# Expert tables gathered by indirect DMA in float32 in place of one-hot products

### What does this kernel compute?

```python
def kmoe(x_flat, W_router, A, B, scale, bias, d_in1, d_in2, d_out1, d_out2, top_k):
    logits = x_flat @ W_router.T                 # 64 experts
    vals, idx = jax.lax.top_k(logits, top_k)     # top_k = 2
    probs = jax.nn.softmax(vals, axis=-1)
    xs = x_flat.reshape(-1, d_in1, d_in2)
    Ag = A[idx]
    Bg = B[idx]
    Y = jnp.einsum('nkoi,nij,nkpj->nkop', Ag, xs, Bg)
    out = jnp.einsum('nkop,nk->nop', Y, probs).reshape(-1, d_out1 * d_out2)
    return out * scale + bias
...
h = kmoe(x_flat, W_up, A_up, B_up, ..., 32, 32, 64, 64, 2)
h = jax.nn.gelu(h, approximate=False)
y = kmoe(h, W_down, A_down, B_down, ..., 64, 64, 32, 32, 2)
```

### Which lines change?

The split and the one-hot products go. The two chosen experts of each row, and the probabilities times the scale, are moved to the partitions where their rows are needed by small float32 matmuls with fixed selections (`move_up`, `move_down`). GpSimd then issues indirect DMAs from the float32 tables in DRAM: per turn 2 + 2 for the up tables (128 rows of 8 KB each) and 4 + 4 for the down tables (128 rows of 4 KB each), into four row buffers of 128x2048, each used by an up and a down table in turn. ACT multiplies the probabilities into the fetched `A` rows, and reads the down products in place of VectorE's `weigh`. VectorE turns each buffer with one transpose of 128x2048, eight a turn, and turns `x` once a turn instead of twice. The down output has a PSUM tile of its own. Routing runs one turn earlier, so a stage has eleven steps instead of ten. The two down tables are rearranged on the host, so that each half of a row is contiguous. The core of the diff (removed bodies and the other helpers of the same kind are left out):

```diff
-def split_tables(nc, st, a, tab):
...
-            if tab:
-                split(pool)
...
-            def gather(w, s, j):
...
+        rows = {"A": [st.sb(f"rows_A{m}", [P, TAB]) for m in range(2)], "B": [st.sb(f"rows_B{m}", [P, TAB]) for m in range(2)]}
...
+        y_ps = st.ps("y", [P, 32, 32])
...
+            def move_up(s):
+                pe.wait_ge(S["routed_up"], s + 1)
+                for m in range(2):
+                    for k in range(2):
+                        mm = nc.tensor.matmul(moved["up"][:, 2 * m:2 * m + 2], tab["rows_up"][m][k], picked["up"][:, k, :],
+                                              start=(k == 0), stop=(k == 1))
+                mm.then_inc(S["moved_up"], 1)
...
+            for s in range(-2, NS + 1):
+                up, down, nxt, later = there(s), there(s - 1), there(s + 1), there(s + 2)
+                if up:
+                    for u in range(4):
+                        up_right(s, u)
                 for u in range(4):
                     if up:
+                        up_left(s, u)
+                    if nxt and u == 1:
+                        move_up(s + 1)
                 for u in range(4):
                     if down:
                         down_right(s - 1, u)
                     if up and u >= 2:
                         router_down(s, 32 * u - 64, 32 * u - 32)
                 for u in range(8):
+                    if later and u == 0:
+                        turn_x(s + 2)
                     if up and u == 1:
                         logits(s, "down")
                     if down:
                         down_left(s - 1, u)
+                    if later and u == 3:
+                        router_up(s + 2)
+                    if later and u == 5:
+                        logits(s + 2, "up")
...
-            def placed(w, s, j):
...
-            def weigh(s, u):
...
+            def place_Au(s, m):
+                dve.wait_ge(S["Au_scaled"], 2 * s + m + 1)
+                if s > 0:
+                    dve.wait_ge(S["left_mm"], 4 * s)
+                nc.vector.transpose(Au[:, m, :, :].rearrange("j n c -> j c n"),
+                                    rows["A"][m][:, :].rearrange("n (c j) -> n c j", j=32)).then_inc(S["Au_placed"], 1)
...
+            def place_Bd(s, m):
+                dve.wait_ge(S[f"Bd_loaded{m}"], 32 * (s + 1))
+                if s > 0:
+                    dve.wait_ge(S["y_mm"], s)
+                nc.vector.transpose(Bd[:, m, :, :, :].rearrange("j n k c -> j (k c) n"),
+                                    rows["B"][m][:, :].rearrange("n (c j) -> n c j", j=32)).then_inc(S["Bd_placed"], 1)
...
+            for s in range(-2, NS + 1):
+                up, down, nxt, later, ended = there(s), there(s - 1), there(s + 1), there(s + 2), there(s - 2)
+                if up:
+                    place_Au(s, 0)
+                if ended:
+                    turn_back(s - 2)
+                if nxt:
+                    best(s + 1, "up")
+                if up:
+                    place_Au(s, 1)
+                if nxt:
+                    shares(s + 1, "up")
+                if down:
+                    place_Bd(s - 1, 0)
+                if nxt:
+                    indices(s + 1, "up")
+                if down:
+                    place_Bd(s - 1, 1)
+                if nxt:
+                    turned(s + 1)
+                if ended and more:
+                    for u in range(4):
+                        stats(s - 2, u)
+                for m in range(2):
                     if down:
+                        place_Ad(s - 1, m)
+                    if later:
+                        norm(s + 2, 2 * m)
+                        norm(s + 2, 2 * m + 1)
+                if up:
+                    best(s, "down")
+                if nxt:
+                    place_Bu(s + 1, 0)
+                if up:
+                    shares(s, "down")
+                if nxt:
+                    place_Bu(s + 1, 1)
+                if up:
...
+            def fetch(out, sem, table, ind):
+                nc.gpsimd.indirect_dma_start(out=out, out_offset=None, in_=table,
+                                             in_offset=bass.IndirectOffsetOnAxis(ap=ind, axis=0)).then_inc(sem, 16)
...
+            def fetch_Au(s, m):
+                pool.wait_ge(S["index_up"], s + 1)
+                if s > 1:
+                    pool.wait_ge(S["Ad_placed"], 2 * (s - 2) + m + 1)
+                elif s > 0:
+                    pool.wait_ge(S["Au_placed"], m + 1)
+                fetch(rows["A"][m][:, :], S[f"Au_loaded{m}"], tab["A_up"], index["up"][:, m:m + 1])
...
+            def fetch_Bd(s, m):
+                pool.wait_ge(S["index_down"], s + 1)
+                if s + 1 < NS:
+                    pool.wait_ge(S["Bu_placed"], 2 * (s + 1) + m + 1)
+                else:
+                    pool.wait_ge(S["Bd_placed"], 2 * (s - 1) + m + 1)
+                for k in range(2):
+                    fetch(rows["B"][m][:, k * 1024:(k + 1) * 1024], S[f"Bd_loaded{m}"], tab["B_down"],
+                          index["down"][:, 2 * m, k:k + 1])
...
+            for s in range(-2, NS + 1):
                 if there(s - 2):
                     add(s - 2)
                 if there(s + 1):
                     power(s + 1, "up")
+                for m in range(2):
+                    if there(s - 1):
+                        fetch_Ad(s - 1, m)
+                for k in range(2):
+                    if there(s + 1):
+                        fetch_Bu(s + 1, k)
+                if there(s + 2):
+                    bias(s + 2)
                 if there(s - 2) and more:
                     scales(s - 2)
+                for m in range(2):
+                    if there(s + 1):
+                        fetch_Au(s + 1, m)
                 if there(s):
                     power(s, "down")
+                    for m in range(2):
+                        fetch_Bd(s, m)
             add(NS - 1)
             if more:
...
-            def copy_choices(s, w):
...
-            def scale_x(s, k):
...
+            def read_down(s, u):
+                act.wait_ge(S["down_mm"], 4 * s + u + 1)
+                nc.scalar.copy(Bd[:, :, 8 * u:8 * u + 8, :, :].rearrange("p m n k c -> p m n (k c)"),
+                               big(("down", u), s)[:, :, :, :]).then_inc(S["zd_read"], 1)
...
+            def scale_Ad(s, m):
+                act.wait_ge(S["index_down"], s + 1)
+                act.wait_ge(S[f"Ad_loaded{m}"], 32 * (s + 1))
+                for k in range(2):
+                    part = rows["A"][m][:, k * 1024:(k + 1) * 1024]
+                    ins = nc.scalar.activation(part, part, ACT.Copy, scale=factor["down"][:, m, k:k + 1])
+                ins.then_inc(S["Ad_scaled"], 1)
...
+            for s in range(-2, NS + 1):
+                up, down, nxt, later = there(s), there(s - 1), there(s + 1), there(s + 2)
                 for u in range(4):
                     if up:
                         read_right(s, u)
                 for u in range(4):
                     if up:
                         gelu(s, u)
+                    if down and u % 2 == 1:
+                        scale_Ad(s - 1, u // 2)
+                for u in range(4):
+                    if down:
+                        read_down(s - 1, u)
                 if up:
                     copy_logits(s, "down")
+                if later:
+                    copy_turned(s + 2)
+                    copy_logits(s + 2, "up")
+                for m in range(2):
+                    if nxt:
+                        scale_Au(s + 1, m)
...
+        tab.update({w: a["L1_ffn_" + w].rearrange("e o i -> e (o i)") for w in MOE_TABLES})
...
+        if name in ("L1_ffn_A_down", "L1_ffn_B_down"):
+            v = np.ascontiguousarray(v.reshape(E, UI, 2, 32).transpose(0, 2, 1, 3)).reshape(2 * E, UI, 32)
```

More of the change, by code:

```diff
@@ L1223, in _, with blocks @@
             link = chained(dve, link_sem)
[L1225 to L1228, removed]
+            dve.wait_ge(zeroed, 7)
+            def blocks(tile):
+                return tile.rearrange("n (h k c) -> n h k c", h=2, k=2)
+            for m in range(2):
+                for k in range(2):
+                    link(nc.vector.tensor_copy(blocks(tab["rows_up"][m][k])[:, :, k, :], blocks(ident[:, :])[:, :, m, :]))
+                    link(nc.vector.tensor_copy(blocks(tab["rows_down"][m])[:, :, k, :], blocks(ident[:, :])[:, :, m, :]))
+                    link(nc.vector.tensor_copy(blocks(tab["rows_down"][2])[:, m, k, :], blocks(ident[:, :])[:, 1 - m, 1, :]))
+                link(nc.vector.memset(tab["half_no"][64 * m + 32:64 * m + 64, :], 1.0))
             dve.wait_ge(loaded_r, 8 * 16)
@@ L1251, in __init__ @@
         self.index, self.prior, self.buf, held, pos = {}, {}, {}, {}, 0
-        for t in range(-1, NS + 1):
+        for t in range(-2, NS + 1):
             for u, lag in units:
@@ L1263, in done @@
         return self.index[u, s] + 1
```

(164 more changed lines are left out.)

260 lines of the change are left out of this document (69 added, 191 removed).

### What does the profiler show before the change?

The page is one execution under the profiler, slowest core; times in us unless marked ns, Lnnn a source line. Parts: engine busy times, 40 slices in busy tenths (PEclk is TensorE's granted clock), DMA queues, the critical chain, the costliest instruction groups (busy, mean ns, idle before and its releaser), DMA issues. The chain is left out here.

```text
span 2607.8 us, 98628 instructions
## 1 busy us (share of the span) xinstructions
PE 2057.1 (79%) x43014; PEld 1336.9 (51%) x43014; DVE 1814.7 (70%) x3186; ACT 849.3 (33%) x1175; POOL 675.9 (26%) x1110
## 2 busy tenths in 40 slices
PE   6967649999999888978888898554555688888885
PEld 4642225555554465645665566354554355565564
DVE  5556758888888468546777776478888566776764
ACT  2233218777777712222222221031211221221210
POOL 4125621221112369210111110155554200000000
PEclk9978859999999989969999999677877799999997
DMA  2006932222222012000000000000000000000000
GB/s 74 0 1 223 326 106 75 75 74 75 75 69 73 11 44 50 0 2 3 4 4 4 4 4 4 8 1 1 1 0 1 2 3 12 12 12 12 12 12 19
DMA packets 80621, 97.02 MB, mean 37 GB/s; under 512 B 6033, under 2 KB 73266, under 8 KB 79602
## 3 DMA queue, kind: packets, MB, share of 16 engines
q1 hardware_dynamic: 79154, 90.50, 10.8%
q10 hardware_dynamic: 1088, 0.66, 0.1%
HBM read 49.19 MB, written 41.94 MB: 35 GB/s over the span
## 5 line engine op out<-in xcount | busy, mean ns | idle before, releaser
L867 DVE TENSOR_REDUCE mlaa_mx<-mlaa_maxp 128x1 f32<-128x512 f32 (+2 forms) x640 | 412.6, 687 | 77.4 <-PE mlaa_maxp L987 70.1
L815 ACT ACTIVATE mlaa_probs<-mlaa_expp 128x1024 f32<-128x1024 f32 x320 | 329.0, 1029 | 96.5 <-PE mlaa_expp L987 95.9
L1934 PE MATMUL window_oT<-ident,window_weighed 128*128 128x128 f32 x768 | 105.7, 308 | 147.3 <-DVE window_weighed L2155 147.3
L1557 DVE STREAM_TRANSPOSE moe_Bd<-moe_gat 128x512 f32<-128x512 f32 x128 | 125.5, 1054 | 97.5 <-PE moe_gat L1359 97.5
L1041 PE MATMUL mlaa_sump<-mlaa_probs,mlaa_v_aug 128*32 128x512 f32 (+3 forms) x2048 | 190.9, 446 | 0.0
L1557 DVE STREAM_TRANSPOSE moe_Bu<-moe_gat 128x512 f32<-128x512 f32 x128 | 128.0, 1041 | 82.0 <-PE moe_gat L1347 81.8
L1934 PEld LDWEIGHTS window_oT<-ident,window_weighed 128*128 128x128 f32 x768 | 103.9, 223 | 149.0 <-DVE window_weighed L2155 76.1
L1021 PE MATMUL mlaa_maxp<-mlaa_KS,mlaa_QS 64*128 64x512 bf16 (+3 forms) x1024 | 128.9, 310 | 45.5 <-DVE mlaa_select L894 27.5
L1429 PE MATMUL moe_big<-moe_Bd,moe_Ad 64*32 64x32 f32 x8192 | 119.3, 204 | 56.7 <-issue 52.2
L1557 DVE STREAM_TRANSPOSE moe_Ad<-moe_gat 128x512 f32<-128x512 f32 x128 | 125.4, 1054 | 52.7 <-PE moe_gat L1359 52.6
L1757 ACT COPY moe_Bu<-moe_big 128x1024 f32<-128x1024 f32 x64 | 64.8, 1013 | 295.6 <-PE moe_big L1376 295.6
(11 more groups left out here) (287 smaller groups left out, 4310.2 us busy)
## 6 DMA issues: line engine op xcount, KB each, us to landing
mlaa_QS<-mla_q SPq DMA_DIRECT2D x64, 256.0 KB, 2.7
mlaa_KS<-mla_k SPq DMA_DIRECT2D x64, 256.0 KB, 3.0
mla_q<-mlap_qpart SPq DMA_DIRECT2D x16, 384.0 KB, 2.6
mla_k<-mlap_kpart SPq DMA_DIRECT2D x16, 384.0 KB, 3.2
x<-in_L_attn_x SPq DMA_DIRECT2D x8, 512.0 KB, 8.1
mla_q<-mlap_qpart SPq DMA_DIRECT2D x16, 256.0 KB, 2.8
mla_q<-mlap_qspare SPq DMA_DIRECT2D x16, 256.0 KB, 2.7
mla_k<-mlap_kpart SPq DMA_DIRECT2D x16, 256.0 KB, 3.5
```

The costliest lines, as they stand in the source:

```text
L815: nc.scalar.activation(probs[s % 2][:, u, :], exp_ps[exps.buf[f"E{u}", s]][:, :], ACT.Exp)\
L867: nc.vector.tensor_reduce(out, max_ps[maxs.buf[f"M{u}", s]][:, :].rearrange("p (n k) -> p n k", n=n), AX.X, ALU.max).then_inc(max_free, 1)
L1557: nc.vector.transpose(out, src).then_inc(S["gat_read"], 1)
L1934: mm = nc.tensor.matmul(oT_ps[t // 4][:, t % 4, :], weighed[o % 3][:, t, :], ident[:, :], start=(o == 0 and t in (t0, 4)), stop=(o == WKEY ...
```

### How fast was the old version?

| | before |
|---|---|
| time, median of 3 runs (lowest to highest) | 2611.35 us (2608.93 to 2615.42) |
| profiled execution: its own time / span | 2609.74 / 2607.8 us |
| PE, DVE, ACT, POOL busy | 2057.1, 1814.7, 849.3, 675.9 us |
| DMA queue q1: packets, MB, share of 16 engines | 79154, 90.50, 10.8% |
| chain of waits that ended last: PE, DVE | 15%, 4% of the span |

### What happened to the run time?

Run time stayed within half a per cent, down by 0.29%.

| | before | after |
|---|---|---|
| time, median of 12 runs (lowest to highest) | 2613.91 us (2606.92 to 2621.44) | 2607.61 us (2597.96 to 2617.35) |
| ratio, 95% interval | | 0.9971 (0.9957 to 0.9985) |
| PE, DVE, ACT, POOL busy | 2057.1, 1814.7, 849.3, 675.9 us | 1886.8, 1682.9, 981.6, 788.2 us |
| span of the profiled execution | 2607.8 us | 2606.0 us |

The account below looks back on a forecast made before the run. It took TensorE and VectorE waiting for each other as the bound: 248 us less in 16 turns, about 30 us back for filling, about 18 us less in feed-forward, 2611 - 236 = 2375, stated as 2390 us (2310 to 2520).

Parts of the forecast that it names:

- 18 us of TensorE's products and their handoffs to VectorE: Expert stages: one-hot products for four tables removed, 18 us of TensorE a turn, with their handoffs.
- a turn of 49 us: Expert stages: a turn falls from about 64.5 to 49 us, 16 x 15.5 = 248 us less over all turns.
- TensorE is left with about 38 us: Expert-stage turn: TensorE's busy time falls from 56.3 to about 38 us.
- 11 us of waits: Expert-stage turn: waits left over beside TensorE's about 38 us, in a turn put at 49 us.
- The 28.7 us: Expert stages before: TensorE and VectorE said to wait for each other, 28.7 us in six turns for one table alone.
- 26 us a turn, hidden: Expert-stage fetches: 12 indirect DMAs bring 8.4 MB a turn, 26 us at 321 GB/s, hidden under 49.
- rows come late, below 120 GB/s: Expert-stage fetches, strongest way to be slower: rows at 120 GB/s or below, turn 70 us, whole about 2700 us; slower 0.08.
- The feed-forward stage without the split of the tables: Second feed-forward stage: the splitting of the tables goes, about 18 us less.
- VectorE's work of a turn: Expert-stage turn: VectorE keeps about 33 us of transposes, gives away weighing and one turn of x: about 39 us.

### Why was the prediction wrong?

The prediction forecast 2390 us: a turn of an expert stage falling from 64.5 to 49 us, since 18 us of TensorE's products and their handoffs to VectorE go. Measured were 2607.61 us and a turn of 64.0 us in the first expert stage before and after.

**The main cause.** In the expert stages TensorE waits for the arrival of its instructions, in blocks of 256, and hardly for VectorE. In the first stage this idle time, which the profile puts down to "issue" (nothing that it shows), grew from 6.5 to 17.3 us a turn. Among the small products it stands every 128 of them with their 128 weight loads, and all 42 idle stretches of over 0.5 us in five turns ended 1.26 to 1.62 us after a packet of the DMA queue that carries TensorE's instructions had ended (before, all 29 did, 1.25 to 1.61 us). The Trainium skill, "Advanced Engine Details and Errata", section "ISA Cache", has instructions cached in lines of 16 KB, 256 instructions. The trace agrees: packets of 16.4 KB on the instruction queue, gaps 128 products apart.

The one-hot products were long and few (72 packets of instructions in five turns were left of 79), and those among the right products (the first small products of a row, 512 a turn) lay inside the steps of the blocks: before, these blocks started 3.4 to 4.2 us apart in the first stage; without the one-hot products, and with the rows cut to 128 B per partition, 3.4 to 4.0 us apart. So taking them away left these blocks as far apart as they were, and the fetched rows then delayed the blocks. With the rows cut to 128 B per partition, everything else as changed, the kernel took 2514.8 us and a turn 56.8 us; with 8.4 MB a turn of data that no engine reads sent through the DMA engines beside that, dense as the rows are, the turn was 64.4 us again.

**The account of a turn.** Of TensorE's 64.0 us in the first stage, 1.8 us of waits for VectorE and 14.2 us of products did go (its busy time less that of the six large groups of products that both kernels have: 17.9 to 3.8 us). Back came 10.8 us of idle time on instructions (6.5 to 17.3) and 5.3 us in these common groups themselves (187.0 to 213.3 us in five turns; neighbouring groups overlap a little, so these two figures are good to about 1 us). The granted clock was 0.76 in place of 0.99, and the right products, at 2.4 GHz before and nearly all at 1.2 GHz after, went from 34.5 to 46.8 us in five turns. What the clock alone costs stays open: no run held it at 2.4 GHz in the changed kernel, and what brings it down was not tried.

**The step that failed: a turn of 49 us, from "TensorE is left with about 38 us" and so 11 us of waits.** It took the idle time of TensorE as handoffs with VectorE, which leave with the products. The 28.7 us that it cites for them are VectorE's waits for TensorE. TensorE's own waits for VectorE were 2.1 us a turn before, and three times that, 6.5 us, was idle time that no engine ended. Measured were 46.4 us of products and 17.6 us of idle time. With the rows cut to 128 B it was 44.4 and 12.3 us, so the bytes cost 7.2 us of a turn, most of it idle time on instructions (17.3 against 11.0 us). The other 7.8 us that were missing to 49 us are for the most part products: the common groups took 41.4 us a turn there in place of 37.4, at a clock of 0.81, and the products that move the choices, which the forecast put at nothing, take 2.8 us. That the idle time without the bytes came near the forecast's 11 us is luck: 11.0 of the 12.3 us were spent on instructions and not on handoffs.

Where 16 other long products a turn (the bias, 5.0 us busy) were taken out of the changed kernel, only 1.4 us came off a turn. That looks like the same loss, but most of what came back there was the 256 products behind them at a lower clock (7.51 us at 0.50 against 5.29 us at 0.89), and less of it idle time.

**The fetches.** The forecast priced them by their bandwidth (26 us a turn, hidden) and feared that rows come late, below 120 GB/s. The price was right (the DMA engines were busy for 0.39 of a turn, 25 us, and moved 264 to 370 GB/s while rows came in one turn looked at closely), and the rows came on time: 5 to 8 us from issue to landing, and in five turns no wait of TensorE for a transpose is left. The harm was to a third party: blocks of instructions 5.4 to 5.6 us apart while the DMA engines were 76 to 95% busy, 3.6 to 3.7 us apart without. With half of the bytes a turn was 59.5 us, between the two.

**What was right.** The feed-forward stage without the split of the tables: 18 us forecast, 18.0 us measured (166.56 to 148.52 us). VectorE's work of a turn: 39 us forecast, 40.0 to 41.9 measured. GpSimd's issues cost 0.95 us each and ended no wait of weight.

### What carries over to other kernels?

Before taking long instructions off an engine, look at how its idle time ends: idle on "issue" in regular steps of the same number of instructions, each ending just behind a packet of the instruction queue, is supply. Long products inside such a step cost little here, and taking them away gave little back; fewer instructions, or less data beside them, shortened the idle time. Long products can also go with a higher clock for the small ones behind them, and that clock was gone with them when the bias products were left out. Bytes that hide under compute by their bandwidth can still delay the instructions of an engine that runs thousands of small products; dense bursts were worse than the same bytes spread out (64.4 against 59.1 us a turn, one run each).

### What was not expected of the hardware?

The end of an expert stage got longer with indirect DMAs in it. GpSimd's last add of the first stage and its first instruction of the next one, before and after:

```profile
1681.58 2.34 POOL L1679 TENSOR_TENSOR x<-x,moe_xnT 128x1024 f32<-128x1024 f32 x1 [23.08 <-DVE moe_xnT L1619]
...
1690.97 0.10 POOL L2024 MEMSET window_haloT<- 128x4 f32 x1 [1.12 <-POOL rstd L188]
```
```profile
1665.37 2.34 POOL L1624 TENSOR_TENSOR x<-x,moe_xnT 128x1024 f32<-128x1024 f32 x1 [22.47 <-DVE moe_xnT L1560]
...
1682.73 0.10 POOL L2009 MEMSET window_haloT<- 128x4 f32 x1 [9.11 <-remote]
```

From the add's end to the next stage it is 7.1 us before and 15.0 after, with a wait of 9.11 us on something outside the core's engines; with the rows cut to 128 B it was 9.10 us too, so it doesn't depend on the bytes. At the end of the program 5.3 us more pass as well (3.0 to 8.3 us behind the last add; with the rows cut 8.3 too). With the 5.2 us that the first stage itself took longer from the routers' tables to its last add, this used up the gain of the feed-forward stage. What is waited for was not tried.
